# A recurrent layer and an LSTM in one loop: TensorE's waits by one semaphore for each place in the group, and x1 to its buffer by GpSimd

## What was changed

TensorE's waits in the loop compare semaphores with the loop's register. Before, one semaphore counts every step, and the step's number is worked out in a register for each wait. After, lstm_h and the recurrent h have one semaphore for each place in a group, counted up by 4, so that n itself serves for all four. The waits for x_mm and for the turned z leave TensorE; ScalarE waits for x_mm before its last tanh of a group. The wait for the recurrent h stands ahead of the o products. GpSimd copies x1 to x1_mm where a DMA did.

```diff
         def ring(s):
             return s // PHASES % RING
+        def wait_rnn_h(engine, s):
+            if s < LEAD:
+                engine.wait_ge(rnn_h_ready, s + 1)
+            else:
+                engine.wait_ge(rnn_h_next[s % PHASES], (s - LEAD) // PHASES * PHASES + PHASES)
+        def signal_rnn_h(instruction, s):
+            if s < LEAD:
+                instruction.then_inc(rnn_h_ready, 1)
+            else:
+                instruction.then_inc(rnn_h_next[s % PHASES], PHASES)
+        def wait_lstm_h(engine, k, t):
+            engine.wait_ge(lstm_h_ready[k][t % PHASES], t // PHASES * PHASES + PHASES)
...
                 sp.dma_start(out[:, g:g + 1], y_down[:, g % RING:g % RING + 1]).then_inc(slot_free[g % RING], 16)
-            def load_x1_mm(g):
-                sp.wait_ge(x_acc_ready, g)
-                sp.wait_ge(x1_ready, min((g + 1) * PHASES, T))
-                sp.dma_start(x1_mm[:], x1[:, g % RING]).then_inc(x1_mm_loaded, 16)
             def load_x_mm(g):
...
                     pool.wait_ge(x_acc_ready, 1)
-                if p == 0 and g > RING:
-                    pool.wait_ge(x1_mm_loaded, 16 * (g - RING))
                 if g >= RING:
                     pool.wait_ge(y_ready, s - RING * PHASES + 1)
-                pool.wait_ge(rnn_h_ready, s + 2)
+                wait_rnn_h(pool, s + 1)
                 nc.gpsimd.tensor_tensor(x1[:, ring(s), :, cols(p)], x_down[:, g, :, cols(p)],
                                         rnn_h[:, (s + 1) % PHASES, :, cols(p + 1)], ALU.add).then_inc(x1_ready, 1)
+            def fill_x1_mm(g):
+                pool.wait_ge(x1_ready, min(g * PHASES + PHASES, T))
+                pool.wait_ge(x_acc_ready, g)
+                nc.gpsimd.tensor_copy(x1_mm[:], x1[:, g % RING]).then_inc(x1_mm_ready, PHASES)
...
                     pool.wait_ge(x_rest_loaded, 16)
                 add_x1(s)
+                if s >= PHASES and s % PHASES == PHASES - 1:
+                    fill_x1_mm(s // PHASES)
+            fill_x1_mm(GROUPS)
...
                     act.wait_ge(x1_ready, min(s - PHASES + 1, T))
+                if s >= LEAD - 1 and p == PHASES - 1:
+                    act.wait_ge(x_mm_loaded, 16 * ((s + 1 - LEAD) // PHASES + 1))
                 z = rnn_z.rearrange("q (k c) -> q k c", c=LANES)[:, :, cols(p)]
                 if s >= LEAD:
-                    nc.scalar.activation(rnn_h[:, (s + 1) % PHASES, :, cols(p + 1)], z, TANH).then_inc(rnn_h_ready, 1)
+                    signal_rnn_h(nc.scalar.activation(rnn_h[:, (s + 1) % PHASES, :, cols(p + 1)], z, TANH), s + 1)
                 else:
                     for k in range(HALVES):
                         last = nc.scalar.activation(rnn_h[:, (s + 1) % PHASES, k, cols(p + 1)], z[:, k], TANH,
                                                     bias=rnn_b[:, k:k + 1])
-                    last.then_inc(rnn_h_ready, 1)
+                    signal_rnn_h(last, s + 1)
...
                 dve.wait_ge(tanh_c_ready[k], t + 1)
                 nc.vector.scalar_tensor_tensor(out=lstm_h[:, (t + 1) % RING, k], in0=tanh_o[:, k], scalar=1.0, in1=tanh_c[k],
-                                               op0=ALU.add, op1=ALU.mult).then_inc(lstm_h_ready[k], 1)
+                                               op0=ALU.add, op1=ALU.mult) \
+                    .then_inc(lstm_h_ready[k][(t + 1) % PHASES], PHASES)
             def make_y(t):
                 r, p = ring(t), t % PHASES
                 if p == 0:
                     dve.wait_ge(slot_free[r], t // (RING * PHASES) * 16 + 16)
-                dve.wait_ge(lstm_h_ready[1], t + 2)
+                wait_lstm_h(dve, 1, t + 1)
                 nc.vector.scalar_tensor_tensor(out=y_down[:, r, :, cols(p)], in0=lstm_h[:, (t + 1) % RING], scalar=0.5,
...
                 turned(rnn_acc, ones[:], lambda j: b_parts[:, j], start=True)
-            def rnn_step(s_reg, s, group_x=None):
+            def rnn_step(s, group_x=None):
                 p = s % PHASES
                 if group_x is not None:
-                    if s > 0:
-                        pe.wait_ge(rnn_z_turned, s_reg)
                     if s >= LEAD:
                         rnn_bias()
                     rnn_input(group_x, start=s < LEAD)
-                pe.wait_ge(rnn_h_ready, s_reg + 1)
+                if s < LEAD:
+                    wait_rnn_h(pe, s)
                 for k in range(HALVES):
...
             def lstm_step(n, p):
-                pe.wait_ge(lstm_h_ready[0], n)
+                pe.wait_ge(lstm_h_ready[0][p], n)
                 lstm_products(p, 0, IFG0, 0, IFG)
                 lstm_product(p, 0, IFG1, 0)
                 lstm_product(p, 0, IFG1, 1, range(EARLY - TILES))
-                pe.wait_ge(lstm_h_ready[1], n)
+                pe.wait_ge(lstm_h_ready[1][p], n)
                 lstm_products(p, 1, IFG0, 0, IFG).then_inc(gate_sums_ready[0], 1)
                 lstm_product(p, 0, IFG1, 1, range(EARLY - TILES, TILES))
                 lstm_product(p, 0, IFG1, 2)
                 lstm_products(p, 1, IFG1, 0, IFG).then_inc(gate_sums_ready[1], 1)
+                pe.wait_ge(rnn_h_next[p], n)
                 for half in range(HALVES):
                     lstm_product(p, 0, OUT0 + half, 0)
                 for half in range(HALVES):
                     lstm_product(p, 1, OUT0 + half, 0).then_inc(o_sums_ready[half], 1)
-            def group(first):
+            def group(n):
                 for p in range(PHASES):
-                    n = first + p if p > 0 else first
                     lstm_step(n, p)
-                    if p == 0:
-                        pe.wait_ge(x_mm_loaded, n * (16 // PHASES) + (16 - 16 // PHASES))
-                    rnn_step(n + (LEAD - 1), p + LEAD, x_mm[:] if p == 0 else None)
+                    rnn_step(p + LEAD, x_mm[:] if p == 0 else None)
                     if p == 1:
-                        pe.wait_ge(x1_mm_loaded, first * (16 // PHASES) + (16 - 16 // PHASES))
+                        pe.wait_ge(x1_mm_ready, n)
                         lstm_input(x1_mm[:], 0)
...
                     rnn_input(x_down[:, 0])
                     pe.wait_ge(rnn_wh_loaded, 16)
-                rnn_step(s, s, x_down[:, 1] if s == PHASES else None)
+                if s == PHASES:
+                    pe.wait_ge(rnn_z_turned, s)
+                rnn_step(s, x_down[:, 1] if s == PHASES else None)
                 if s < LEAD - 4:
```

More of the change, by code:

```diff
@@ L102, in two_layer_program @@
         x_mm_loaded = sem("x_mm_loaded")
-        x1_mm_loaded = sem("x1_mm_loaded")
         slot_free = [sem(f"slot_free{r}") for r in range(RING)]
@@ L119, in two_layer_program @@
         rnn_h_ready = sem("rnn_h_ready")
+        rnn_h_next = [sem(f"rnn_h_next{p}") for p in range(PHASES)]
         x1_ready = sem("x1_ready")
+        x1_mm_ready = sem("x1_mm_ready")
         x_acc_ready = sem("x_acc_ready")
@@ L135, in two_layer_program @@
         tanh_c_ready = sems("tanh_c_ready")
-        lstm_h_ready = sems("lstm_h_ready")
+        lstm_h_ready = [[sem(f"lstm_h_ready{k}_{p}") for p in range(PHASES)] for k in range(HALVES)]
         y_ready = sem("y_ready")
@@ L182, in _ @@
                     store(g - 1)
-                load_x1_mm(g + 1)
                 load_x_mm(g + RING + 1)
@@ L188, in _ @@
                 sp.wait_ge(slot_free[r], 16 + 16 * GROUPS // RING)
-            sp.wait_ge(x1_mm_loaded, 16 * GROUPS)
             sp.wait_ge(x_mm_loaded, 16 * (GROUPS + 1))
@@ L286, in _ @@
                 nc.vector.tensor_scalar(lstm_h[:, 0, k], cond_down[:, k], 2.0, None, ALU.mult) \
-                    .then_inc(lstm_h_ready[k], 1)
+                    .then_inc(lstm_h_ready[k][0], PHASES)
             def rnn_turn(s):
@@ L291, in rnn_turn @@
                 if s > 0:
-                    dve.wait_ge(rnn_h_ready, s + 1)
+                    wait_rnn_h(dve, s)
                 nc.vector.transpose(rnn_z, rnn_acc[:, 0:F]).then_inc(rnn_z_turned, 1)
```

## The computation

```python
# layer 0, for each t
h = tanh(x[t] @ Wx0 + b0 + h @ Wh0);  x1[t] = x[t] + h
# layer 1, for each t
i, f, o, g = split(x1[t] @ Wx1 + b1 + h1 @ Wh1, 4)
c = sigmoid(f) * c + sigmoid(i) * tanh(g)
h1 = sigmoid(o) * tanh(c);  out[t] = x1[t] + h1
```

## Where the time went without the edit

| what | value |
|---|---|
| time, median of 3 runs | 502.02 us (501.19 to 503.99) |
| the profiled execution: time, span | 501.76 us, 500.0 us |
| PE, PEld busy | 468.5 us (94%), 403.0 us (81%) |
| DVE, ACT busy | 386.4 us (77%), 289.8 us (58%) |
| POOL busy | 54.6 us (11%) |
| mean granted clock | 0.983 |

### One profiled run, no edit

The page is one execution under the profiler, slowest core; times in us unless marked ns, Lnnn a source line. Parts: engine busy times, 40 slices in busy tenths (PEclk is TensorE's granted clock), DMA queues, the critical chain, the costliest instruction groups (busy, mean ns, idle before and its releaser), DMA issues.

```text
span 500.0 us, 86502 instructions
## 1 busy us (share of the span) xinstructions
PE 468.5 (94%) x39380; PEld 403.0 (81%) x39380; DVE 386.4 (77%) x3180; ACT 289.8 (58%) x1810; POOL 54.6 (11%) x261
## 2 busy tenths in 40 slices
PE   7489999999999999999999999999999999999997
PEld 3478888888788888888888888888888888888886
DVE  4248888878878888887887888788777888878776
ACT  3236666666556666666655666666665666566664
POOL 1001111111011111111101111101111111110100
PEclk9759999999999999999999999999999999999999
DMA  8200000000000000000000000000000000000000
GB/s 292 99 10 11 16 18 11 14 16 15 11 17 16 9 17 17 12 14 16 17 9 17 16 11 16 16 14 11 17 16 10 16 16 12 14 17 14 11 17 11
DMA packets 29324, 11.61 MB, mean 23 GB/s; under 512 B 28368, under 2 KB 28624, under 8 KB 28880
## 3 DMA queue, kind: packets, MB, share of 16 engines
q1 hardware_dynamic: 28824, 11.06, 8.3%
q10 hardware_dynamic: 440, 0.01, 0.1%
HBM read 6.86 MB, written 2.10 MB: 18 GB/s over the span
## 4 chain that ended last, share of the span: by engine, by line
PE 82%; DVE 8%; issue 4%; ACT 3%; DMA 3%; ACTq 0%; POOL 0%; SPq 0%; DVEq 0%
PE gate_acc L465 56%; PE rnn_acc L426 15%; PE x_acc L426 11%; ACT gates L248 3%; DVE terms L334 3%; DVE gate_acc L316 2%; DMA x_mm<-x 1%; DMA lstm_b<-lstm_b_dram 1%; DVE lstm_h L348 1%; DVE bank L339 1%; DVE rnn_turned L293 1%; ACT rnn_h L242 0%; ACT bank L257 0%; DVE gates L339 0%; POOL x L208 0%
## 5 line engine op out<-in xcount | busy, mean ns | idle before, releaser
L465 PEld LDWEIGHTS gate_acc<-lstm_h,lstm_wh 128*32 128x32 f32 x32768 | 310.9, 111 | 77.5 <-DVE lstm_h L348 65.6
L465 PE MATMUL gate_acc<-lstm_h,lstm_wh 128*32 128x8 f32 x32768 | 333.2, 179 | 23.7 <-DVE lstm_h L348 16.4
L334 DVE SCALAR_TENSOR_TENSOR terms<-gates 128x16 f32<-128x16 f32 x512 | 89.7, 175 | 77.7 <-ACT gates L248 71.3
L248 ACT ACTIVATE gates<-gate_acc 128x24 f32<-128x24 f32 x512 | 97.4, 190 | 65.7 <-PE gate_acc L465 12.8
L426 PE MATMUL rnn_acc<-rnn_wh,rnn_h 128*8 128x64 f32 (+3 forms) x4224 | 112.4, 224 | 3.2 <-ACT rnn_h L242 3.1
L239 ACT ACTIVATE rnn_h<-rnn_turned 128x16 f32<-128x16 f32 x256 | 55.3, 216 | 103.3 <-DVE rnn_turned L293 102.9
L316 DVE TENSOR_TENSOR gate_acc<-x_sums,lstm_b 128x48 f32<-128x48 f32 (+1 forms) x512 | 100.2, 196 | 2.4 <-ACT tanh_o L253 1.6
L208 POOL TENSOR_TENSOR x<-x_down,rnn_h 128x16 f32<-128x16 f32 x256 | 54.1, 221 | 428.1 <-DVE y_down L356 213.2
L339 DVE SCALAR_TENSOR_TENSOR bank<-terms 128x8 f32<-128x8 f32 x512 | 89.1, 174 | 8.9
L253 ACT ACTIVATE tanh_o<-gate_acc 128x8 f32<-128x8 f32 x512 | 89.5, 175 | 11.1 <-PE gate_acc L465 1.6
L257 ACT ACTIVATE bank<-bank 128x8 f32<-128x8 f32 x512 | 83.0, 162 | 17.1 <-DVE bank L339 1.7
(11 more groups left out here) (29 smaller groups left out, 31.6 us busy)
## 6 DMA issues: line engine op xcount, KB each, us to landing
x_mm<-x_dram SPq DMA_DIRECT2D x65, 32.0 KB, 1.7
x_mm<-x SPq DMA_DIRECT2D x64, 32.0 KB, 1.8
y_dram<-y_down SPq DMA_DIRECT2D x64, 32.0 KB, 1.5
x_down<-x_dram SPq DMA_DIRECT2D x1, 1888.0 KB, 7.8
lstm_wx<-lstm_wx_dram SPq DMA_DIRECT2D x1, 1024.0 KB, 6.4
lstm_wh<-lstm_wh_dram SPq DMA_DIRECT2D x1, 1024.0 KB, 8.3
rnn_wx<-rnn_wx_dram SPq DMA_DIRECT2D x1, 256.0 KB, 2.9
rnn_wh<-rnn_wh_dram SPq DMA_DIRECT2D x1, 256.0 KB, 3.1
```

The source lines that it names most:

```text
L248: nc.scalar.activation(gates[k][:, 0:IFG], gate_acc[:, IFG0 + k, 0:IFG * BATCH], TANH, scale=SUM_SCALE) \
L334: nc.vector.scalar_tensor_tensor(out=terms[k][:], in0=gates[k][:, 0:2], scalar=1.0, in1=gates[k][:, 2:4], op0=ALU.add, op1=ALU.mult).then_ ...
L465: last = nc.tensor.matmul(gate_acc[LANES * j:LANES * j + LANES, b, BATCH * i:BATCH * i + BATCH], lstm_wh[:, k, j, LANES * n:LANES * n + LA ...
```

## Timing with the edit

The edit cost 4.0% of the run time.

The kernel after takes 522.49 us (median of 6 runs, 521.63 to 524.65) against 502.54 us for the kernel before in the same comparison (6 runs): a ratio of 1.0400, 95% interval 1.0372 to 1.0428. It is 20 us slower.

What follows compares the result with a forecast made beforehand. The prediction took the circle through lstm_h to bound each step, counted nothing for the 20 us of register arithmetic hidden in TensorE's wait, and subtracted 1.0 us of x1 waits from 502.0: 501.0 us, range 496.5 to 506.0.

Steps and rivals of the forecast that it cites:

- The circle through h sets the step: In the loop, the circle through lstm_h, not TensorE's 94% busy time, bounds a step, which takes 1.83 us.
- That TensorE waits for h in nearly every step: In the loop, TensorE's weight loads idled 52.1 us in 199 steps waiting for h, 0.26 us a step.
- The register arithmetic taken from TensorE is worth nothing: TensorE's queue: 0.32 us a group, 20 us over 64 groups, fits into the wait for h; nothing gained.
- The waits for the transfer of x1, 1.0 us, as the gain: TensorE's waits that ended at the x1 transfer, four in all, go when GpSimd copies x1: 1.0 us saved.
- The strongest way to slower: The rnn_h wait ahead of the o products breaks TensorE's run: 51 ns, 256 steps, 13 us more; called less likely.
- The slower side: Whole kernel: slower by over 0.5%, chance 0.19.
- the sum, 502.0 less 1.0: Whole kernel: 502.0 us less only the 1.0 us of x1 waits gives 501.0 us.

## Review

### Why the prediction was wrong

**The main cause.** The change made VectorE's instruction that makes h add 4 to its semaphore instead of 1, so that TensorE could compare it with the loop's register as it is. An instruction that adds 4 no longer carried its own wait: the wait for the tanh of c became an entry of its own in VectorE's queue, ahead of each of the 512 h's, and h then started 102 ns behind the end of that tanh instead of 32. (These are medians over the third step of each group, in ns from TensorE's first weight load of the step: 1673 less 1409 less the tanh's 162, against 1603 less 1409 less 162.) h is the last link of the circle that sets the step, so a step went from 1819 to 1889 ns, and 70 ns in 256 steps are 17.9 us of the 20 measured. With this one part of the change put into the kernel before the time was 522.94 us against 503.22; with the changed kernel's signals all by 1, and the loop's register counting groups instead of steps, it was 504.28. With every signal by 1 in the kernel before and a second wait ahead of h, so that the wait for the tanh of c stood alone again, it was 522.29.

**The circle through h sets the step: right.** By these medians the step grew by the 70 ns by which h came later. That TensorE waits for h in nearly every step is less sure: the profile names h as what ended its wait 189 times in 256 steps before.

**The register arithmetic taken from TensorE is worth nothing: near enough, for another reason.** The estimate was some ten operations a group and 20 us. The trace of the kernel before has 512 operations that the change takes away, eight a group and 16.6 us. Every one of them runs while TensorE's loads or products are busy, so they were hidden under TensorE's own work and not in its wait for h. The changed kernel with signals by 1 has none of them, and took 504.28 us against 503.22. A gain of 2 to 3 us under the cost of the copy isn't excluded.

**The waits for the transfer of x1, 1.0 us, as the gain: not seen in the time.** In the trace of the kernel after TensorE waits for no x1 in its loop any more, but the changed kernel with signals by 1 is 1.1 us slower than before, by the ratio of 1.0022. The copy had no term, and it pushes back: in that trace VectorE's update of c takes 238 ns where it overlaps the copy (61 times) and 174 elsewhere, and the first step of a group is 63 ns longer than before by the mean, 4.0 us over 64 groups. The other three steps are 32 ns shorter together, 2.0 us. Whether that gain comes from the transfer, the arithmetic or the moved waits, no run tells apart.

**The strongest way to slower, TensorE held up at the o products by the wait for the recurrent h, 514 us: did not come.** The tanh of o starts 1302 ns after the step's first load, 1303 before, and TensorE waited for the recurrent h at these products 4 times, 0.9 us in all. The slower side came, by another way.

**The step that failed** is the sum, 502.0 less 1.0. It went through what leaves TensorE's queue and looked at the new semaphores only from the side that waits. What the giver of a signal pays had no term, and that missing term measured 70 ns a step. The trace of the kernel before had the clue: VectorE's turn of x_sums (its transpose of the LSTM's input sums) adds 4, and its first call, with a single wait, has that wait as an entry of its own in the queue (one of 21 ns, at 15.7 us), while the wait of h, which adds 1, has none.

The Trainium skill says on the page "Trainium Kernel Development and Optimization", section "Key Constraints", that compute semaphores are to be incremented by 1. Increments by 4 work in these runs; what following that sentence is worth here is the difference between 522.49 and 504.28 us.

The page "Perfetto Trace Analysis" of the Trainium skill, section "Identifying Dependency Chains", says that an instruction which waits for several engines may get EventSemaphore instructions in front of it. The trace of the kernel before with a second wait ahead of h agrees: 512 such entries of 21 ns, and 522.29 us. In the kernel after h has one wait and gets one all the same, which the traces here tie to the signal by 4.

What stays open is the rest of 1 to 2 us: GpSimd's copy once in a group, what the register arithmetic gave back, and steps that now and then run long (26 of the 209 steps from 40 to 248 are over 3% above the median of their place in the group in the kernel after, 17 in the kernel before). With x1 brought by DMA again the changed kernel took 522.22 us, too close to 522.49 to tell. Why an entry listed at 21 ns delays h by 70 is open. Whether the builder of the program or the chip is why a signal by 4 and a wait don't go together wasn't tried either.

### What to carry to other kernels

Cost a new synchronization scheme at the instruction that gives the signal too: on the path that sets the time it should have one wait and add 1, since a wait that has to stand alone delayed its instruction by 70 ns here. Look in the queue rows for the lines of waits: a single wait whose line has no entries is carried by its instruction, and a line that gets entries after a change may have become a link of the chain. If a register can't be compared as it is, change what the register counts (groups instead of steps), not what the signals add.

### What the hardware showed that was not expected

- A wait that is listed at 21 ns in VectorE's queue costs 70 ns on the path when it is the one that ends last: h started 102 ns behind the end of the tanh of c instead of 32. A wait that stands alone and ends early shows no such delay: in the kernel before 510 entries of 21 ns, for the kept c, stand ahead of the terms, and the terms of half 0 start 32 ns behind the end of the tanh of the gates (medians: 990 less 768 less its 190).
- Which wait is carried counts. With two waits ahead of h, the first one written (c, always there) left no entry and the second, the late one, stood alone.
- A copy of 0.24 us by GpSimd stretched a VectorE instruction that began just behind it: in the kernel after the terms, which began 42 ns behind the copy, took 218 ns (59 times) and 175 elsewhere. The update of c that had begun 57 ns ahead of the copy kept its 175 ns. The Trainium skill, page "SBUF — State Buffer", section "Who interferes with whom", says that a VectorE instruction with two SBUF inputs contends with a GpSimd instruction that reads SBUF. The trace agrees: the terms read two inputs from SBUF, and the copy reads x1 there.
